# Causal attention inside a two-layer decoder: matmuls in row and column groups of the array, transposes of pairs of heads, and a pipeline of three couples of sequences

### Which function is being tuned?

```python
def _L1_attn_ref(x, Wq, Wk, Wv, Wo, q_scale, k_scale):
    q = jax.nn.silu(x @ Wq.T)
    k = jax.nn.silu(x @ Wk.T)
    v = jax.nn.silu(x @ Wv.T)
    ...
    scores = jnp.einsum('bhnd,bhmd->bhnm', q_dir, k_dir)
    ...
    scores = scores * (r_q * sq) * (jnp.swapaxes(r_k, -2, -1) * sk)
    mask = jnp.tril(jnp.ones((N, N), dtype=bool))
    scores = jnp.where(mask, scores, -jnp.inf)
    probs = jax.nn.softmax(scores, axis=-1)
    out = jnp.einsum('bhnm,bhmd->bhnd', probs, v)
    out = out.transpose(0, 2, 1, 3).reshape(B, N, D)
    return out @ Wo.T
```

### What was edited?

The stage is written anew, with the 16 couples unrolled in place of a loop. All queries, keys and values are loaded at the start, in two parts (4 couples and 12). For the scores the 128 features are taken as four groups of 32 rows, four heads each: a matmul uses 32 rows of the array and gives four heads, and each group has a bank of its own. The mask goes into the banks ahead of the scores, by a bf16 matmul of the identity with the mask. VectorE takes the maximum and subtracts it straight from the banks. The probabilities are not divided; two heads at a time are transposed (112 columns of weights). The values are expanded by GpSimd so that a matmul with 32 columns of weights gives 32 output features on their own quarter of the partitions, already transposed, and a second set of matmuls with ones in place of the values gives the sums of the exponentials on the same layout; VectorE inverts the sums and multiplies. TensorE takes in each step the scores of couple u, the values of couple u - 2 and the transposes of couple u - 1. In the diff, removed lines of the stage are cut (they are in the listing above).

```diff
@@ -1409,145 +1409,194 @@
-def causal_attention(nc, bank, qkT_dram, v_dram, oT_dram, consts, I):
...
+def causal_attention(nc, psum, bank, qkT_dram, v_dram, oT_dram, consts, I):
+    COUPLES = SEQS // 2
     ROWS = 64 + SEQ
...
+    Q = 2 * SEQ
+    HB = HEADS // 4
+    W = HB * SEQ
+    FIRST = 4
+    SCORES, TURNED, VALUES = 0, 4, 6
     with Stage(nc, "ca") as g:
...
+        qk = g.sb("qk", [D, 2, COUPLES, 2, SEQ])
+        v = g.sb("v", [Q, COUPLES, 2, D])
+        kx = [g.sb(f"kx{i}", [D, 2, HB, SEQ]) for i in range(2)]
+        vx = [g.sb(f"vx{i}", [Q, 2 * HB, 2, 32]) for i in range(2)]
         p = [g.sb(f"p{i}", [ROWS, HEADS, SEQ]) for i in range(2)]
...
+        pT = [g.sb(f"pT{i}", [Q, PAIRS, 2 * 64]) for i in range(2)]
+        mx = [g.sb(f"mx{i}", [ROWS, HEADS]) for i in range(2)]
+        inv = [g.sb(f"inv{i}", [D, Q]) for i in range(2)]
+        oT = g.sb("oT", [D, COUPLES, Q])
+        causal, causalb = g.sb("causal", [ROWS, SEQ]), g.sb("causalb", [ROWS, SEQ], BF16)
+        rowhead, pairhead = g.sb("rowhead", [D, HB]), g.sb("pairhead", [Q, 2, 32])
+        ident, identb = consts["ident"], consts["identb"]
+        loaded = [g.sem(f"couples_loaded{i}") for i in range(2)]
+        S = {n: g.sem(n) for n in ("mask_rounded", "k_expanded", "v_expanded", "s_ps", "max", "shifted", "exp", "pT_ps", "pT",
+                                   "o_ps", "inverted", "normed", "stored")}
+        scores_ps = psum[0:ROWS, SCORES:SCORES + 4, 0:W].rearrange("p r (m k) -> p r m k", m=HB)
+        def turned_of(i):
+            return psum[0:Q, TURNED + i, 0:4 * ROWS].rearrange("p (j q) -> p j q", j=4)
+        def values_of(b):
+            return psum[:, VALUES + b, 0:Q]
+        def sums_of(b):
+            return psum[:, VALUES + b, Q:2 * Q]
+        def wait_couple(e, u):
+            e.wait_ge(loaded[0], 16 * 6)
+            if u >= FIRST:
+                e.wait_ge(loaded[1], 16 * 3)
         with nc.Block() as block:
             @block.sync
             def _(e):
...
+                qk_src = qkT_dram.rearrange("d a (c s n) -> d a c s n", s=2, n=SEQ)
+                v_src = v_dram.rearrange("(c s p) d -> p c s d", s=2, p=SEQ)
+                for i, (lo, hi) in enumerate(((0, FIRST), (FIRST, COUPLES))):
+                    e.dma_start(qk[:, :, lo:hi, :, :], qk_src[:, :, lo:hi]).then_inc(loaded[i], 16)
+                    if i == 0:
+                        for dst, src in ((rowhead, "rowhead"), (causal, "causal"), (pairhead, "pairhead")):
+                            e.dma_start(dst[tuple(slice(None) for _ in dst.shape)], I[src]).then_inc(loaded[0], 16)
+                    for h in range(2):
+                        e.dma_start(v[h * SEQ:(h + 1) * SEQ, lo:hi, :, :], v_src[:, lo:hi]).then_inc(loaded[i], 16)
+                oT_dst = oT_dram.rearrange("d (c q) -> d c q", q=Q)
+                for lo in range(0, COUPLES, FIRST):
+                    hold(e, S["normed"], lo + FIRST)
+                    e.dma_start(oT_dst[:, lo:lo + FIRST], oT[:, lo:lo + FIRST, :]).then_inc(S["stored"], 16)
+                hold(e, S["stored"], 16 * (COUPLES // FIRST))
             @block.tensor
             def _(e):
...
+                def scores(u):
+                    b = u % 2
+                    if u == 0:
+                        e.wait_ge(S["mask_rounded"], 1)
+                    if u:
+                        e.wait_ge(S["shifted"], u)
+                    for r in range(4):
+                        e.matmul(bank[SCORES + r][0:ROWS, 0:W], identb[0:ROWS, 0:ROWS], bc(causalb[:, :], HB, 1), start=True, stop=True, skip_group_check=True)
+                    wait_couple(e, u)
+                    e.wait_ge(S["k_expanded"], u + 1)
+                    for r in range(4):
                         for s in range(2):
...
+                            m = e.matmul(bank[SCORES + r][64 * s:64 * s + SEQ, 0:W], qk[32 * r:32 * r + 32, 0, u, s, :],
+                                         kx[b][32 * r:32 * r + 32, s, :, :], start=False, stop=True, skip_group_check=True)
+                    m.then_inc(S["s_ps"], 1)
+                def transposes(u):
+                    b = u % 2
+                    e.wait_ge(S["exp"], u + 1)
+                    for j in range(PAIRS):
+                        if u and j % 4 == 0:
+                            e.wait_ge(S["pT"], 2 * (u - 1) + j // 4 + 1)
+                        m = e.transpose(bank[TURNED + j // 4][0:Q, j % 4 * ROWS:(j % 4 + 1) * ROWS],
+                                        p[b][:, 2 * j:2 * j + 2, :].rearrange("p h k -> p (h k)"), ident[0:ROWS, 0:ROWS])
+                        if j % 4 == 3:
+                            m.then_inc(S["pT_ps"], 1)
+                def values(u):
+                    b = u % 2
+                    e.wait_ge(S["v_expanded"], u + 1)
+                    e.wait_ge(S["pT"], 2 * u + 2)
+                    if u >= 2:
+                        e.wait_ge(S["normed"], u - 1)
+                    for s in range(2):
+                        for k in range(2):
+                            for c in range(4):
+                                e.matmul(bank[VALUES + b][32 * c:32 * c + 32, s * SEQ:(s + 1) * SEQ], vx[b][:, s * HB + c, k, :],
+                                         pT[b][:, 2 * c + k, 64 * s:64 * s + SEQ], start=(k == 0), stop=(k == 1))
+                    for k in range(2):
+                        for c in range(4):
+                            m = e.matmul(bank[VALUES + b][32 * c:32 * c + 32, Q:2 * Q].rearrange("p (s q) -> p s q", s=2), pairhead[:, k, :],
+                                         pT[b][:, 2 * c + k, :].rearrange("p (s q) -> p s q", s=2)[:, :, 0:SEQ], start=(k == 0), stop=(k == 1))
+                    m.then_inc(S["o_ps"], 1)
+                for u in range(COUPLES + 2):
+                    if u < COUPLES:
+                        scores(u)
+                    if u >= 2:
+                        values(u - 2)
+                    if 1 <= u <= COUPLES:
+                        transposes(u - 1)
             @block.scalar
             def _(e):
...
+                def exp(u):
+                    b = u % 2
+                    e.wait_ge(S["shifted"], u + 1)
+                    e.activation(p[b][:, :, :], p[b][:, :, :], ACT.Exp).then_inc(S["exp"], 1)
+                def turned(u):
+                    b = u % 2
+                    if u >= 2:
+                        e.wait_ge(S["o_ps"], u - 1)
+                    for i in range(2):
+                        e.wait_ge(S["pT_ps"], 2 * u + i + 1)
+                        e.copy(pT[b][:, 4 * i:4 * i + 4, 0:ROWS], turned_of(i)).then_inc(S["pT"], 1)
+                for u in range(COUPLES + 1):
+                    if u < COUPLES:
+                        exp(u)
+                    if u:
+                        turned(u - 1)
             @block.vector
             def _(e):
...
+                e.wait_ge(loaded[0], 16 * 6)
+                e.tensor_copy(causalb[:, :], causal[:, :]).then_inc(S["mask_rounded"], 1)
+                def norm(u):
+                    b = u % 2
+                    e.wait_ge(S["o_ps"], u + 1)
+                    e.reciprocal(inv[b][:, :], sums_of(b)).then_inc(S["inverted"], 1)
+                    e.wait_ge(S["inverted"], u + 1)
+                    e.tensor_tensor(oT[:, u, :], values_of(b), inv[b][:, :], ALU.mult).then_inc(S["normed"], 1)
+                def shift(u):
+                    b = u % 2
+                    e.wait_ge(S["s_ps"], u + 1)
+                    e.tensor_reduce(mx[b][:, :].rearrange("p (r m) -> p r m", r=4), scores_ps, AX, ALU.max).then_inc(S["max"], 1)
+                    e.wait_ge(S["max"], u + 1)
+                    if u >= 2:
+                        e.wait_ge(S["pT_ps"], 2 * (u - 1))
+                    e.tensor_tensor(p[b][:, :, :].rearrange("p (r m) k -> p r m k", r=4), scores_ps,
+                                    bc(mx[b][:, :].rearrange("p (r m) -> p r m", r=4), SEQ, 3), ALU.subtract).then_inc(S["shifted"], 1)
+                for u in range(COUPLES + 2):
+                    if u < COUPLES:
+                        shift(u)
+                    if u >= 2:
+                        norm(u - 2)
             @block.gpsimd
             def _(e):
...
+                def expand_keys(u):
+                    b = u % 2
+                    wait_couple(e, u)
+                    if u >= 2:
+                        e.wait_ge(S["s_ps"], u - 1)
+                    e.tensor_tensor(kx[b][:, :, :, :], bc(qk[:, 1, u, :, :], HB, 2), bc(bc(rowhead[:, :], 2, 1), SEQ, 3), ALU.mult).then_inc(S["k_expanded"], 1)
+                def expand_values(u):
+                    b = u % 2
+                    if u >= 2:
+                        e.wait_ge(S["o_ps"], u - 1)
+                    e.tensor_tensor(vx[b][:, :, :, :], bc(v[:, u, :, :].rearrange("p s (c x) -> p (s c) x", x=32), 2, 2),
+                                    bc(pairhead[:, :, :], 2 * HB, 1), ALU.mult).then_inc(S["v_expanded"], 1)
+                for u in range(COUPLES + 1):
```

(47 more changed lines are left out.)

### What does the profiler show before the change?

One profiled execution on the slowest core, in us unless ns is written; L12 is line 12 of the kernel. 1 busy time (PEld: TensorE's weight loads), 2 busy tenths in 40 slices (PEclk: granted clock), 3 DMA queues, 4 the chain that ended last, 5 costly groups with the idle time before them and its releaser, 6 DMA issues. The chain is left out here.

```text
span 3373.9 us, 77071 instructions
## 1 busy us (share of the span) xinstructions
PE 2622.7 (78%) x25656; PEld 1619.0 (48%) x25656; DVE 2072.3 (61%) x4033; ACT 1426.5 (42%) x3034; POOL 1172.3 (35%) x1028
## 2 busy tenths in 40 slices
PE   1101799999999996299526761899999999995896
PEld 0100466666666664155214540566666666663453
DVE  7794577777777775644582221677777777775344
ACT  0100355555555553044212224455555555552342
POOL 3664333333333330099405431333333333320000
PEclk6555799999999997599866665899999999996898
DMA  0001555555565552277210013666555555551212
GB/s 20 22 27 41 114 115 111 113 115 110 116 118 113 112 103 62 63 178 175 70 53 14 16 39 94 119 116 116 112 118 113 113 112 113 113 98 51 84 55 62
DMA packets 238357, 304.48 MB, mean 90 GB/s; under 512 B 107103, under 2 KB 174735, under 8 KB 238271
## 3 DMA queue, kind: packets, MB, share of 16 engines
q1 hardware_dynamic: 238279, 303.50, 42.6%
HBM read 127.79 MB, written 28.17 MB: 46 GB/s over the span
## 5 line engine op out<-in xcount | busy, mean ns | idle before, releaser
L702 DVE TENSOR_REDUCE xa_mx<-bank 112x1 f32<-112x500 f32 x1536 | 1040.6, 678 | 488.1 <-PE bank L597 448.9
L649 ACT ACTIVATE xa_probs<-bank 125x448 f32<-125x448 f32 x1536 | 834.7, 543 | 787.9 <-PE bank L554 787.6
L554 PEld LDWEIGHTS bank<-xa_qstack,xa_kstack 98*125 98x125 bf16 x6144 | 597.4, 138 | 117.1 <-issue 4.6
L597 PE MATMUL bank<-xa_kstack,xa_qstack 98*112 98x500 bf16 x1536 | 645.3, 421 | 5.0 <-issue 4.7
L563 PE MATMUL bank<-xa_probs,xa_v 125*32 125x112 f32 x12288 | 614.9, 272 | 8.9 <-ACT xa_probs L649 7.6
L716 POOL TENSOR_TENSOR xa_krest<-xa_kf,xa_kparts 128x500 f32<-128x500 f32 x186 | 210.7, 1133 | 1142.3 <-DVE xa_kparts L691 1108.4
L554 PE MATMUL bank<-xa_qstack,xa_kstack 98*125 98x112 bf16 x6144 | 596.8, 220 | 0.0
L563 PEld LDWEIGHTS bank<-xa_probs,xa_v 125*32 125x32 f32 x12288 | 244.7, 108 | 279.3 <-ACT xa_probs L649 98.0
L1179 DVE TENSOR_TENSOR ex_weighted<-ex_relu,ex_cB 128x448 f32<-128x448 f32 x264 | 176.9, 671 | 250.6 <-ACT ex_relu L1171 227.2
L597 PEld LDWEIGHTS bank<-xa_kstack,xa_qstack 98*112 98x112 bf16 x1536 | 194.4, 127 | 263.0 <-issue 249.2
L538 PE MATMUL bank<-xa_ctx,xa_wk 128*128 128x500 f32 x384 | 217.8, 650 | 115.2 <-DMA xa_kstack<-in_key_rows 100.8
(11 more groups left out here) (222 smaller groups left out, 2829.1 us busy)
## 6 DMA issues: line engine op xcount, KB each, us to landing
xa_kstack<-xa_kparts SPq DMA_DIRECT2D x1024, 140.6 KB, 4.1
xa_ctx<-in_ctxT SPq DMA_DIRECT2D x64, 750.0 KB, 4.2
ex_cB<-expert_weights SPq DMA_DIRECT2D x68, 448.0 KB, 5.6
xa_qstack<-query_operands SPq DMA_DIRECT2D x64, 168.0 KB
ex_cB<-expert_weights SPq DMA_DIRECT2D x8, 896.0 KB, 4.3
query_operands<-sa_qx SPq DMA_DIRECT2D x64, 84.0 KB
query_operands<-pr_qx SPq DMA_DIRECT2D x64, 84.0 KB
ex_wu<-in_up SPq DMA_DIRECT2D x66, 64.0 KB, 1.8
```

What stands on the lines that cost most here:

```text
L554: m = e.matmul(bank[SCORES + k][0:CH, c * Q:(c + 1) * Q], ks[b][:, j, lo:lo + CH], qs[b][:, j, :], start=True, stop=True)
L597: e.matmul(bank[k][0:Q, 0:KB], qs[b][:, j, :], ks[b][:, j, k * KB:(k + 1) * KB], start=True, stop=True).then_inc(S["max_ps"], 1)
L649: e.activation(pt[k][:, :, :], bank[SCORES + k][0:CH, 0:CB * Q].rearrange("p (c q) -> p c q", c=CB), ACT.Exp).then_inc(S["probs"], 1)
L702: e.tensor_reduce(mx3[w % 2][:, k:k + 1], bank[k][0:Q, 0:KB], AX, ALU.max).then_inc(S["bank_max"], 1)
```

### How fast was the old version?

| what | value |
|---|---|
| device time, median of 3 runs | 3390.79 us (3387.59 to 3393.08) |
| span of the profiled execution | 3373.9 us |
| busy TensorE matmul, share of the span | 78% |
| busy VectorE | 61% |
| busy ScalarE | 42% |
| busy GpSimd | 35% |
| mean granted clock of TensorE, share of full speed | 0.857 |

### What was expected?

The prediction took TensorE, as busiest engine, to bound the causal attention stage: 16 periods of 6.2 us (99 us) plus 20 us give 119 us, 118 saved from 3390.8, so 3272 us, range 3240 to 3305.

### Faster or slower?

The kernel now needs 4.9% less time.

The changed kernel takes 3222.66 us (median of 4 runs, 3221.06 to 3223.76) where the kernel before took 3389.19 us (median of 4): ratio 0.9513, 95% interval 0.9499 to 0.9526. It is 166.5 us faster. The forecast was 3272 us with a range of 3240 to 3305: the direction held, the size did not.

The account below looks back on a forecast made before the run.

Parts of the forecast that it names:

- the closed turn of the kernel before: Causal attention stage: the next loads wait until the value matmuls release the buffers; GpSimd sits idle 131.1 us until they land.
- the 20 us for filling, draining and the last store: Causal attention stage: allowance beside the 16 periods, 20 us, two thirds of an old turn (29.6 us).
- 6.2 us of TensorE for each couple: Causal attention stage: expected TensorE time per couple, 6.2 us, with row and column groups overlapping in part and less idling.
- 119 forecast: Causal attention stage after the change: 16 periods of 6.2 us (99 us) and 20 us, in place of 237 us.
- the sum of 8.1 us: TensorE per couple without overlap: scores 2.96, mask 0.74, transposes 1.41, values 2.98; 8.1 us, giving 3304 us in all.
- Overlap taken as partial: TensorE in the causal stage: scores in row groups and values in column groups overlap in part, 6.2 us a couple.
- the busiest engine: Causal attention stage: after loading ahead and staggering three couples only this engine should count; TensorE, at 6.2 us a couple.
- about 2.3 us and a small division: VectorE per couple in the causal stage: about 1.24 + 1.09 us and a small division, staying below TensorE's 6.2 us.
- the 131 us of GpSimd's idle time: Old causal stage: GpSimd idle for 131.1 us until the next loads land, which loading ahead was to address.
- The way to the slower side: Causal stage: grouped matmuls drain one after another, each a full record; 21.8 us a couple, 3523 us in all; slower 0.03.

### Why was the prediction wrong: the right direction, and a TensorE period that was 1.7 times too long?

The main cause of the 159 us that the causal stage lost (236.9 to 77.5 us) is in two parts of about the same size. One is the work of a couple: fewer and shorter TensorE records that run in different row and column groups at the same time, and no GpSimd pass and no mask addition between the vector steps. Alone, with one couple in flight, that brought the stage to 163.9 us, 73.0 less; how this divides among them and the loading ahead was not separated. The other is that a second couple fills the gaps of the first: with two in flight the stage took 82.5 us, with three 77.5, 86.4 less than with one. The split holds for this order of steps: the kernel before had two couples in a turn, and the run with one couple gave up that overlap too.

- **What held.** The direction, the closed turn of the kernel before as the thing to break, and the 20 us for filling, draining and the last store: 77.5 - 16 x 3.60 leaves 19.9. That the 20 us fit is in part luck. They were taken as two thirds of an old turn; what they stand for is 8.8 us up to the first scores (1772.40 to 1781.18), 10.3 us from the start of the last subtraction to the end of the stage, and first periods of up to 4.35 us.
- **The step that failed: 6.2 us of TensorE for each couple, taken as the period.** The period was 3.60 us, with TensorE busy for 2.9 of them, and 16 x 2.6 = 41.6 us is the whole miss of the stage (119 forecast, 77.5 measured). Two things were wrong in the term.
- **Durations read at a lower clock.** The term, and the sum of 8.1 us behind it, which stood for no overlap at all, came from busy times of the old stage, where the granted clock was 0.64, between its two levels of 1.2 GHz (0.50) and 2.4 GHz (1.00). The changed kernel had 1.00 from its fourth couple on. In the run in which successive matmuls stay in one group, TensorE was busy all the time at 0.99, and a couple took 5.37 us: scores 2.45 where the sum had 2.96, values and sums 1.57 where it had 2.98, transposes and mask 1.35 where it had 2.15. So even with next to no overlap the period lies below 6.2. How much of the 2.7 us between 8.1 and 5.37 is the clock, and how much the new shapes of the records, was not separated. The clock is a large part: the same 16 score records, up to the maximum, took 4.8 us at 0.50 and 2.56 at 0.99.
- **Overlap taken as partial.** With the groups in use the period is 3.60 and not 5.37. The 16 score records take 0.74 us up to the maximum in place of 2.56, a factor of 3.5 with eight places on the array (four row groups, two halves of the columns); values and sums take 0.94 in place of 1.57. This is worth 36.5 us of the stage (114.0 to 77.5). The Trainium skill, "TensorE: Matmul & The Clock Gate", section "Part 3: Packing small matmuls — row/col tiling", says that matmuls on different tiles of the array run at the same time, with 3.07 times the speed for four row tiles. This trace agrees that they overlap; its 3.5 is for eight places and is no test of the 3.07.
- **TensorE was no longer the limit by itself.** The prediction took it for the busiest engine and held VectorE below it, with about 2.3 us and a small division. In the changed kernel TensorE is busy for 37.0 of 46 us and VectorE for 40.4, or 3.2 us a couple, since the division is a reciprocal of 0.85 us and a product of 0.27. The period is a loop, as the timeline shows it: subtraction 1.09, mask and scores 1.27, maximum 1.09, with one set of score banks; TensorE's own row adds some 0.1 us to every other period. No run had a second set of banks. With the reciprocal of 0.85 us replaced by a copy of 0.26 the period did not move (3.53 and 3.67 us), and VectorE waited 0.59 us longer. The Trainium skill, "TensorEngine Tiling (Array Packing)", section "PSUM Bottleneck", warns that tiling does not speed up emptying PSUM, and that this may become the limit. The trace agrees: the two passes over the banks are 2.18 of 3.60 us.
- **Loading ahead was worth little by itself.** The prediction named the 131 us of GpSimd's idle time behind the loads. Of these, 52.3 lay before the stage began: the first wait, of 55.9 us, ended at 1770.69, 3.6 us into the stage. The kernel before, unrolled and with all loads first, lost 6.8 us of 236.9. The waits for keys within the turns, 16.3 us, were gone, but a turn still took 27.4 us (27.3 to 30.3 before): the wait for the softmax grew by 6.4 us, the first scores came 2.7 us later, and TensorE's busy time did not fall (162.4 and 163.9 us).
- **The way to the slower side** (each grouped record paying its full length, 21.8 us a couple) did not occur: a score record's mean is 370 ns, but 16 of them end within 0.74 us.

The clock's part of the gain from the stagger is not separated by a run of its own. The rows bound it: with one couple in flight the clock was 0.53 and the period 9.52; with two in flight periods of 6.14 (while the clock was low) and 3.83 occurred in one run; with three, 4.35 and 3.60. An estimate from these rows: the larger part of the step from one couple to two is overlap of engines (9.5 to 6.1), and the smaller is the clock (6.1 to 3.8).

### What carries over to other kernels?

When durations of matmuls are carried from an old stage to a new one, read the granted clock behind them, and ask what the new one will be. Here the old stage had 0.64, the new kernel 1.00 with TensorE busy for 37.0 of 46 us, and the same kernel with one couple in flight 0.53 with TensorE busy for 27.3 of 50. The same 16 score records in one group took 4.8 us at 0.50 and 2.56 at 0.99. When small matmuls lie in different row and column groups, price them as running at the same time (3.5 times faster here), and then look for the next loop: here, by the timeline, it ran through the single set of score banks, and neither cheaper VectorE work outside it nor a third couple moved the stage by more than 5 us. Two couples in flight already took most of what the stagger gives.

### What did the runs show of the hardware?

The clock stayed at its lower level for longer than expected. With all successive matmuls in one group, TensorE was busy for 18.7 of 22 us at the start of the stage and the granted clock stayed at 0.50 for three couples; later, at 65 of 65 us, it was 0.99. With one couple in flight it was 0.53 over the whole stage (27.3 of 50 us busy in its middle).

A removed wait can come back elsewhere on the same engine, and the granted clock of a step can change with it. With all loads first, the old stage lost 16.3 us of waits for keys, while its transposes and values, unchanged in shape and number, took 8.3 us longer (49.5 and 67.5 in place of 45.2 and 63.5) and its scores 6.2 us less (41.2 in place of 47.4). Over the stage the granted clock was nearly the same, 0.63 against 0.64. The values of a turn tell more: with the loads in the loop they took 6.8 to 7.2 us in the first four turns (0.89 in the first) and 8.6 to 9.2 in the last four (0.63 to 0.69); with all loads first they took 8.6 to 8.7 us from the second turn on (0.69 in the second).
